# Batch 1 projected in three passes of fp32r parts, units of maxima between half products, a group's first values one step later, and the last residual behind a piece of w1

### Which function is being tuned?

```
x = x + tanh(g_xattn) * attention(layernorm(x), ctx)       # x: 4 x 512 x 256, 16 heads of 16
#   q, k, v = layernorm(x) @ w_qkv.T;  k and v get 512 rows of ctx ahead of their own 512
#   softmax(q k^T / 4) v, then @ w_proj.T + b_proj
x = x + tanh(g_ffn) * moe(layernorm(x))
#   8 experts of 256 -> 1024 -> 256 (gelu), top 2 by softmax(x @ router_w),
#   the first 256 tokens of each expert for each of the two choices, + bias
```

### Which lines change?

The products of batch 1 use w_qkv and the normalised rows cut in parts ahead of the steps: ScalarE makes w_qkv_hi (before, GpSimd made it in step 12), GpSimd w_qkv_lo, ScalarE xnT_hi and VectorE xnT_lo. On TensorE one unit stands behind every half product, where two stood behind a whole one. In the steps the first values of a group (both halves) are multiplied at its step 3, where the first half was at step 2. The routing of the batches 0 and 1 moves back by up to 11 steps. GpSimd's residual of the last batch stands behind its cut of w1 for the second expert, and not ahead of it. The tiles w_qkv and xnT get places of their own in memory.

```diff
@@ steps_at
-    if 2 <= c <= STEPS + 1:
+    if 2 <= c <= STEPS + 1 and s != 2:
+        if s == 3:
+            yield "values0", 0
         yield ("values0", "values1")[c % 2], (s // 2 - 1) % KT
-    if c == CUT_W_AT:
-        yield "cut_w", 0
-ROUTE_AT = {9: ["attn_t0"], 10: ["attn_t1"], 11: ["proj0"], 13: ["proj1"], 14: ["stats0"], 16: ["stats1"],
-            18: ["variance", "norm"], 24: ["x1_t0"], 25: ["x1_t1"], 27: ["router"], 28: ["router_t"], 30: ["top2"],
-            32: ["expert_of"], 33: ["softmax"], 34: ["ranks"], 36: ["gates"], 40: ["scatter0", "scatter1"], 51: ["residual"]}
+ROUTE_AT = {9: ["attn_t0"], 10: ["attn_t1"], 11: ["proj0"], 13: ["proj1"], 22: ["stats0"], 25: ["stats1"],
+            26: ["variance", "norm"], 35: ["x1_t0"], 36: ["x1_t1"], 38: ["router"], 39: ["router_t"], 40: ["top2"],
+            42: ["expert_of"], 43: ["softmax"], 44: ["ranks"], 46: ["gates"], 48: ["scatter0", "scatter1"],
+            57: ["residual"]}
@@ GpSimd
             pool.memset(v_ones[:, :, :, D:2 * D], 1.0)
+            pool.wait_ge(w_cut, 1)
+            pool.tensor_tensor(w_qkv_lo[:, :, :], w_qkv[:, :, :], w_qkv_hi[:, :, :].bitcast(F32),
+                               ALU.subtract).then_inc(w_cut, 1)
             cut_ctx(1)
...
                         elif what == "set_v":
-                            pool.wait_ge(pv_done, pv.at(-1 - 2 * KT))
+                            pool.wait_ge(pv_done, pv.at(-2 * KT))
...
                         elif what == "residual":
+                            if n == B - 1:
+                                cut_w1(1, 1)
                             hold(5)
                             rows = x_sb[:, n * QT:(n + 1) * QT, :]
                             pool.tensor_tensor(rows, rows, spread(bias_row, QT), ALU.add).then_inc(res_done, 1)
...
-            cut_w1(1, 1)
             pool.wait_ge(res_out, B * 16)
@@ ScalarE
             for n, m in enumerate((1, 3)):
                 act.wait_ge(qkv_ready, n + 3)
                 copy_qk(0, m, bank(4 + n)).then_inc(hi_done, 1)
+                if m == 1:
+                    act.wait_ge(w_in, 16)
+                    act.activation(w_qkv_hi[:, :, :], w_qkv[:, :, :], ACT.Copy).then_inc(w_cut, 1)
...
-                copy_xnT(k, bank(6 + k)).then_inc(xnT_done, 1)
+                act.activation(xnT_hi[:, k, :], bank(6 + k), ACT.Copy).then_inc(xnT_done, 1)
@@ VectorE
+            def cut_xnT(k):
+                dve.wait_ge(xnT_done, 2 + k + 1)
+                dve.tensor_tensor(xnT_lo[:, k, :], bank(6 + k), xnT_hi[:, k, :].bitcast(F32), ALU.subtract) \
+                    .then_inc(xnT_cut, 1)
...
             row_max(1)
+            row_max(2)
             cut_first(3, 5, 4)
-            for u in range(2, LEAD):
+            for u in range(3, LEAD):
                 row_max(u)
-                if u == 7:
+                if u in (7, 8):
+                    cut_xnT(u - 7)
+                if u == 12:
                     link(moments(others[QT:], lambda t: x_sb[:, t, :]))
-                if u == 9:
+                if u == 14:
                     variance(others, linked=False).then_inc(var_done, 1)
@@ TensorE
+            def qk_and_units(m, out):
+                for k in range(2):
+                    mm = pe.matmul(out, w_qkv[:, k, m * P:(m + 1) * P], xnT[:, k, :], start=(k == 0), stop=(k == 1))
+                    if k == 1:
+                        mm.then_inc(qkv_ready, 1)
+                    units(1)
+            def qk_parts_and_units(m, out):
+                for k in range(2):
+                    for i, (w, xn) in enumerate(parts_of(k)):
+                        if m == 0 and i == 2:
+                            pe.wait_ge(xnT_cut, k + 1)
+                        mm = pe.matmul(out, w[:, m * P:(m + 1) * P], xn, start=(k == 0 and i == 0),
+                                       stop=(k == 1 and i == 2))
+                    if k == 1:
+                        mm.then_inc(qkv_ready, 1)
+                    units(1)
...
-            product_qk(3, bank(5)).then_inc(qkv_ready, 1)
-            units(2)
-            for j in range(2):
-                product_v(j, bank(6 + j)).then_inc(qkv_ready, 1)
-                units(2)
+            qk_and_units(3, bank(5))
+            v_and_units(0, bank(6))
+            v_and_units(1, bank(7))
             pe.wait_ge(xn_done, 2)
-            pe.wait_ge(v_out, 2)
             for k in range(2):
+                pe.wait_ge(v_out, k + 1)
                 turn_x(k, bank(6 + k)).then_inc(xnT_ready, 1)
-            units(2)
+                units(1)
             pe.wait_ge(xnT_done, 4)
+            pe.wait_ge(w_cut, 2)
             for half in range(2):
                 pe.wait_ge(lo_done[half], 2)
-            for m in range(3):
-                if m == 2:
-                    pe.wait_ge(hi_done, 4 + 1)
-                product_qk(m, bank(4 + m % 2)).then_inc(qkv_ready, 1)
-                units(2)
-            units(1)
+            qk_parts_and_units(0, bank(4))
+            qk_parts_and_units(1, bank(5))
+            pe.wait_ge(hi_done, 4 + 1)
+            qk_parts_and_units(2, bank(4))
             pe.wait_ge(hi_done, 4 + 2)
-            product_qk(3, bank(5)).then_inc(qkv_ready, 1)
-            units(2)
+            qk_parts_and_units(3, bank(5))
             turn_max(0)
-            product_v(0, bank(6)).then_inc(qkv_ready, 1)
-            units(1)
-            pe.wait_ge(hi_done, 4 + 3)
-            for _ in range(2):
-                keep_busy(2, bank(4))
-                units(1)
+            v_parts_and_units(0, bank(6))
             pe.wait_ge(misc_free, 1)
-            product_v(1, bank(7)).then_inc(qkv_ready, 1)
+            v_parts_and_units(1, bank(7))
+            pe.wait_ge(hi_done, 4 + 3)
             for _ in range(LEAD - unit.n):
                 keep_busy(2, bank(4))
                 units(1)
```

More of the change, by code:

```diff
@@ L113 @@
 WEIGHTS_AT = 170
-CUT_W_AT = 12
-ROUTE_AT = {9: ["attn_t0"], 10: ["attn_t1"], 11: ["proj0"], 13: ["proj1"], 14: ["stats0"], 16: ["stats1"],
-            18: ["variance", "norm"], 24: ["x1_t0"], 25: ["x1_t1"], 27: ["router"], 28: ["router_t"], 30: ["top2"],
-            32: ["expert_of"], 33: ["softmax"], 34: ["ranks"], 36: ["gates"], 40: ["scatter0", "scatter1"], 51: ["residual"]}
+ROUTE_AT = {9: ["attn_t0"], 10: ["attn_t1"], 11: ["proj0"], 13: ["proj1"], 22: ["stats0"], 25: ["stats1"],
+            26: ["variance", "norm"], 35: ["x1_t0"], 36: ["x1_t1"], 38: ["router"], 39: ["router_t"], 40: ["top2"],
+            42: ["expert_of"], 43: ["softmax"], 44: ["ranks"], 46: ["gates"], 48: ["scatter0", "scatter1"],
+            57: ["residual"]}
 LATE_ROUTE_AT = {9: ["attn_t0"], 10: ["attn_t1"], 11: ["proj0"], 13: ["proj1"], 38: ["stats0", "stats1"],
@@ L201, in build @@
         with ExitStack() as early:
[L202 to L205, removed]
             w_qkv_lo = sb("w_qkv_lo", [P, 2, 3 * C], F32R, early)
             xnT_hi = sb("xnT_hi", [P, 2, T], F32R, early)
+            ctxk = sb("ctxk", [P, 2, T], F32, early)
         w1_raw = [sb("w1_raw0", [P, 2, F], F32)]
@@ L222, in build @@
         v_ones = sb("v_ones", [P, KT, H, 2 * D], F32, phase1)
+        with ExitStack() as early:
+            w_qkv = sb("w_qkv", [P, 2, 3 * C], F32, early)
+            xnT = sb("xnT", [P, 2, T], F32, early)
         o_t = sb("o_t", [P, T], F32, phase1)
@@ L308, in build @@
         xn_done, xnT_ready, xnT_done = sem("xn_done"), sem("xnT_ready"), sem("xnT_done")
-        w_cut, xn_hi = sem("w_qkv_cut"), sem("xn_hi")
+        w_cut, xn_hi, xnT_cut = sem("w_qkv_cut"), sem("xn_hi"), sem("xnT_cut")
         qkv_ready, hi_done, v_out = sem("qkv_ready"), sem("hi_done"), sem("v_out")
@@ L731, in steps @@
                             pv.step()
[L732 to L736, removed]
                         elif what == "bias_x":
@@ L1444, in parts_of @@
                 xn_whole, xn_low = xnT_hi[:, k, :], xnT_lo[:, k, :]
-                return [(whole, xn_whole), (whole, xn_low), (low, xn_whole)]
+                return [(whole, xn_whole), (low, xn_whole), (whole, xn_low)]
             def parts_qk(m, out):
@@ L1460, in parts_v, with v_parts_and_units, v_and_units @@
                 return mm
+            def qk_and_units(m, out):
[14 more added lines that the diff above has]
+                    units(1)
+            def v_parts_and_units(j, out):
+                terms = parts_of(0) + parts_of(1)
+                for t in range(2):
+                    at = slice((2 * j + t) * P, (2 * j + t + 1) * P)
+                    for i, (w, xn) in enumerate(terms):
+                        mm = pe.matmul(out[:, t * C:(t + 1) * C], xn[:, at], w[:, 2 * C:3 * C], start=(i == 0),
+                                       stop=(i == len(terms) - 1))
+                    if t == 1:
+                        mm.then_inc(qkv_ready, 1)
+                    units(1)
+            def v_and_units(j, out):
+                for t in range(2):
+                    for k in range(2):
```

(45 more changed lines are left out.)

### What did one profiled run look like?

The page is one execution under the profiler, slowest core; times in us unless marked ns, Lnnn a source line. Parts: engine busy times, 40 slices in busy tenths (PEclk is TensorE's granted clock), DMA queues, the critical chain, the costliest instruction groups (busy, mean ns, idle before and its releaser), DMA issues.

```text
span 673.3 us, 13077 instructions
## 1 busy us (share of the span) xinstructions
PE 640.1 (95%) x4986; PEld 383.0 (57%) x4986; DVE 483.6 (72%) x723; ACT 439.0 (65%) x783; POOL 270.5 (40%) x346
## 2 busy tenths in 40 slices
PE   8989999999999999999999999998699999999993
PEld 7536333334444334444334434466599899989983
DVE  7888999997788997778998895225835644654550
ACT  1423888887677887677887787764625744764550
POOL 6062636011351740260710320275845466347533
PEclk9999999999999999999999999999989999999998
DMA  7699669753129632119854000070554535545012
GB/s 255 222 174 222 201 110 198 134 111 58 63 89 143 144 71 33 64 66 121 216 117 54 1 2 2 9 242 16 179 127 133 167 65 149 164 114 126 9 18 31
DMA packets 49280, 74.42 MB, mean 111 GB/s; under 512 B 6796, under 2 KB 32501, under 8 KB 49224
## 3 DMA queue, kind: packets, MB, share of 16 engines
q1 hardware_dynamic: 42504, 64.05, 40.0%
q0 software_dynamic: 6720, 9.61, 7.2%
HBM read 46.86 MB, written 27.36 MB: 110 GB/s over the span
## 4 chain that ended last, share of the span: by engine, by line
PE 82%; DVE 9%; ACT 4%; issue 3%; POOL 1%; POOLq 0%; DVEq 0%
PE ps L1544 20%; PE ps L1564 18%; PE ps L1738 13%; PE ps L1750 12%; DVE mx L1101 3%; PE ps L1422 2%; PE ps L1382 2%; PE ps L1450 2%; PE ps L1608 2%; ACT pexp L927 2%; PE ps L1431 1%; DVE hid_lo L1333 1%; PE ps L1574 1%; PE ps L1437 1%; PE ps L1599 1%
## 5 line engine op out<-in xcount | busy, mean ns | idle before, releaser
L1101 DVE TENSOR_REDUCE mx<-ps 128x1 f32<-128x1024 f32 x256 | 310.7, 1223 | 34.6 <-PE ps L1382 33.3
L927 ACT ACTIVATE pexp<-ps 128x512 f32<-128x512 f32 x512 | 277.8, 596 | 52.7 <-PE ps L1544 45.6
L1544 PE MATMUL ps<-q,k 50*128 50x512 f32 x512 | 186.5, 443 | 2.4 <-DVE qk L1081 1.3
L1382 PE MATMUL ps<-k,q 48*128 48x512 f32 x512 | 183.5, 444 | 3.3 <-DVE mx L1101 3.3
L1564 PE MATMUL ps<-pexp,v_ones 128*32 128x256 f32 x2048 | 163.4, 391 | 3.8 <-ACT o_t L933 3.3
L1544 PEld LDWEIGHTS ps<-q,k 50*128 50x128 f32 x512 | 76.7, 184 | 91.4 <-ACT pexp L927 53.9
L1564 PEld LDWEIGHTS ps<-pexp,v_ones 128*32 128x32 f32 x2048 | 40.8, 107 | 95.4 <-issue 72.2
L999 ACT ACTIVATE hid<-ps 128x512 f32<-128x512 f32 x64 | 38.4, 600 | 75.5 <-PE ps L1738 69.0
L1382 PEld LDWEIGHTS ps<-k,q 48*128 48x128 f32 x512 | 75.6, 184 | 12.3 <-DVE mx L1101 7.9
L1750 PE MATMUL ps<-w_hi,hid_hi 128*128 128x256 f32 x256 | 74.2, 290 | 5.3 <-DVE hid_lo L1333 5.3
L1333 DVE TENSOR_TENSOR hid_lo<-hid,hid_hi 128x512 fp32r<-128x512 f32 x64 | 51.8, 812 | 36.7 <-ACT hid_hi L1001 36.7
(11 more groups left out here) (195 smaller groups left out, 840.3 us busy)
## 6 DMA issues: line engine op xcount, KB each, us to landing
w_raw<-w SPq DMA_DIRECT2D x16, 1024.0 KB, 7.5
k<-k_parts SPq DMA_DIRECT2D x90, 128.0 KB, 5.2
q<-q_parts SPq DMA_DIRECT2D x90, 64.0 KB, 4.8
xe<-slot_rows SPq DMA_DIRECT2D x9, 518.0 KB, 4.5
slot_rows<-empty SPq DMA_DIRECT2D x16, 259.0 KB, 4.5
ctxk<-ctx_kT SPq DMA_DIRECT2D x4, 512.0 KB, 7.3
v_stash<-ctx_v SPq DMA_DIRECT2D x4, 512.0 KB, 8.4
k_parts<-ctx_hi SPq DMA_DIRECT2D x4, 512.0 KB, 3.9
```

Of the source, the lines that this page charges most:

```text
L927: act.activation(buf[:, 2 * pair + j, :], scores_bank(st.n), ACT.Exp).then_inc(exp_done, 1)
L1101: dve.reduce_max(mx[:, u // SLOTS_PER_GROUP % 2, at:at + 1], bank(2 * (u % 2), 2).rearrange("p a t -> p (a t)"), AX_X).then_inc(max_done, 1)
L1382: mm = pe.matmul(bank(2 * (u % 2) + at), q6[rows, col, qt * P:(qt + 1) * P], k6[rows, col, at * 512:(at + 1) * 512], start=True, stop=True)
L1544: pe.matmul(scores_bank(st.n), k6[rows, col, kt * P:(kt + 1) * P], q6[rows, col, :], start=True, stop=True).then_inc(st_ready, 1)
```

### How fast was the old version?

| | |
|---|---|
| median of 3 runs (lowest to highest) | 675.08 us (674.89 to 675.95) |
| the profiled execution: its time, its span | 674.98 us, 673.3 us |
| TensorE busy | 640.1 us, 95% of the span |
| VectorE busy | 483.6 us, 72% |
| ScalarE busy | 439.0 us, 65% |
| GpSimd busy | 270.5 us, 40% |
| one row maximum on VectorE (line 1101), 256 of them | 1.223 us |
| TensorE waiting for VectorE's maxima (line 1382) | 3.3 us in all |
| TensorE's values waiting for ScalarE's copy of the output (line 1564) | 3.3 us in all |
| TensorE waiting for the low parts of the hidden rows (line 1750) | 5.3 us in all, longest 4.8 |
| stretch 21 to 61 us (the last of the projections and the units ahead of the steps) | TensorE busy 36.69 of 40.00 us |

### What happened to the run time?

Change in run time: -0.53%.

The changed kernel takes 671.35 us (670.98 to 671.48, 5 runs), the kernel before 674.89 us beside it. The ratio is 0.9947 with a 95% interval of 0.9935 to 0.9958: 3.5 us faster, where 11 were forecast and 669.0 was the upper bound of the range. In the experiments, one of five executions of the kernel with the routing put back and four of twelve of the one with plain products took some 13 us longer at a mean granted clock of 0.971 in place of 0.994, and the comparisons leave them out.

What follows compares the result with a forecast made beforehand. TensorE was taken to set the time ahead of the steps, with VectorE's maxima close behind, and to be the limit after the residual's move. The sum was 675.1 - 4 - 0 - 7.3 = 663.8 us, range 660.5 to 669.0.

Steps and rivals of the forecast that it cites:

- The residual of the last batch: Start of the experts: GpSimd's residual behind its cut of w1 saves 4.8 us idle and about 2.5 us half clock, 7.3 us.
- The steps: In the steps: the values' wait for the output's copy (3.3 us) becomes one on the score banks; no change, within 2 us.
- Ahead of the steps: Before the steps: six cheaper products give about 2.6 us, spread maxima most of 3.3 us, less lost overlap; 4 us off.
- The strongest way against it: Slower case: w1's cut still under the last subtraction, 0.4 us in each of 15 groups, interleaved units stall: 679 us; slower 0.04.

### Why was the prediction wrong?

The main cause of the measured outcome: the start of the experts gained 8.3 us and the stretch ahead of the steps 2.5, and the routing of two batches, moved to later steps, gave 6 to 7 us of it back. With the routing alone put back the kernel took 664.7 us, where the changed one took 671.35 and the forecast was 663.8. That these 664.7 us come so near to the forecast is in part luck: the gain ahead of the steps was forecast 1.5 us too large and the one at the experts 1.0 us too small.

- **The residual of the last batch: right in its mechanism, a little larger in size.** The prediction said that GpSimd's work on SBUF tiles holds back VectorE's subtractions of the hidden rows, that TensorE idles 4.8 us for them and then runs at half clock, which it put at 2.5 us, and that the exchange of the residual and the cut saves 7.3 us. The stretch from expert 0 to expert 1 got 8.3 us shorter (32.60 to 24.30): 5.1 us of idle time and 3.2 us of busy time at the half clock. The longest subtraction went from 5.52 us to 0.72, and the granted clock there from 0.50 to 1.00. With the exchange alone in the kernel before, the kernel took 667.99 us, 6.6 less; its profiled execution lost 1.2 us ahead of the steps to an early fall of the granted clock to 0.50, and the execution with the highest mean clock took 666.24. The forecast names two SBUF tiles on GpSimd's side each time; a hold is also seen beside an operation with one. In the kernel before with the residual as a multiplication of one tile, a subtraction still took 2.27 us, but the kernel took 669.67 us, 4.9 less, because the last subtraction then ended ahead of the cut of w1 (480.44 against 481.51). By the Trainium skill, SBUF — State Buffer, section "SBUF: two separate sides", the two engines have one port pair in common that is an exclusive lock for the whole instruction of whichever starts first, and this holds between a vector operation with two SBUF inputs and a GpSimd operation that reads SBUF. The runs agree in that either form of the residual held a subtraction (3.62 us with two operands, 2.27 with one). They differ in that the held subtraction's record starts first (477.06 against 477.69, and 476.95 against 477.61), and in that the shorter hold ended before the operation's own record did (479.22 against 480.42); the measurement decides, as far as the records' times are exact.

- **The steps: the step that failed.** The prediction counted "no change, within 2 us" for the steps. It looked at the values alone, whose wait for the copy of the output it saw turn into one on the ring of score banks, and left the moved routing, which the diff shows, without a term. The steps took 6.9 us more. On the values it was right: with them alone put back the kernel took 671.15 us, the same, and the second score of a group's step 3 starts 0.5 us late behind ScalarE's exponential. The routing is what costs. In a plain step TensorE needs 1.23 us and VectorE 1.22 for its maximum; there is no slack. At its old steps 14 to 18 of a batch the moments and the variance lay beside the projection of a later batch, in steps of up to 2.85 us, and cost nothing. Moved to the steps 22 to 26 they come between maxima, as the timelines of VectorE and then TensorE of the changed kernel show:

```profile
191.35 0.14 DVE L1031 COPY held<-held 128x1 f32<-128x1 f32 x1
191.41 0.74 DVE L1040 BATCH_NORM_STATS2 stats<-x_sb 128x6 f32<-128x256 f32 x2
192.19 1.22 DVE L1109 TENSOR_REDUCE mx<-ps 128x1 f32<-128x1024 f32 x1
193.33 0.14 DVE L1031 COPY held<-held 128x1 f32<-128x1 f32 x1
193.39 0.37 DVE L1047 BATCH_NORM_AGGREGATE meanvar<-stats 128x2 f32<-128x6 f32 x4
...
194.07 4.61 DVE L1109 TENSOR_REDUCE mx<-ps 128x1 f32<-128x1024 f32 x4
...
194.69 0.49 PE L1589 MATMUL ps<-q,k 50*128 50x512 f32 x1
195.34 0.50 PE L1393 MATMUL ps<-k,q 48*128 48x512 f32 x1 [0.16 <-DVE mx L1109]
195.35 0.50 PE L1589 MATMUL ps<-q,k 50*128 50x512 f32 x1
...
196.57 0.49 PE L1589 MATMUL ps<-q,k 50*128 50x512 f32 x1
196.58 0.50 PE L1393 MATMUL ps<-k,q 48*128 48x512 f32 x1
```

A score and a unit (the matmuls of a row maximum) start together where nothing waits (196.57 and 196.58); the kernel places them on different rows of TensorE's array. At 194.69 the score starts alone, and its unit comes 0.65 us later, when VectorE's late maximum has freed the banks. The profile counts 0.16 us of this as a wait: the score ahead of it is busy for most of the time. So the loss appears as busy time of TensorE (2.7 of the 2.9 us that each of the two batches loses) and hardly in the list of waits. With only the moments and the variance back at their old steps, and TensorE's part of the routing left late, 3.3 us came back (668.07 us): the groups of sixteen steps that had held this work, 5 and 9, got 1.46 us shorter each, where the work itself is 2.4 us of VectorE's time. The rest, 3.4 us between that kernel and the one with all of the routing back, sits in the groups 6 and 10 (26.72 for 23.23 us, of which 1.86 stood in group 5 at the old steps; 1.6 us are lost). There VectorE's choice of experts stands in plain steps in the same way, and TensorE's timeline of the changed kernel shows the same picture, beside one wait of another kind:

```profile
215.47 0.33 PE L1707 MATMUL ps<-ident,o_t 128*128 128x128 f32 x1 [0.42 <-ACT neg_m L840]
...
225.51 0.49 PE L1589 MATMUL ps<-q,k 50*128 50x512 f32 x1
226.14 0.50 PE L1393 MATMUL ps<-k,q 48*128 48x512 f32 x1
```

At 225.51 a score stands alone again, and its unit comes 0.63 us later. At 215.47 the router's transpose waits 0.42 us for ScalarE, since its late step is now that of the turn of the maxima; neither the kernel before nor the one with all of the routing back has this wait. No run isolated the shares of the two.

- **Ahead of the steps: the size was off.** The prediction gave 4 us: 2.6 from cheaper products and most of 3.3 us of waits for maxima, less what lost overlap costs. The steps start 2.5 us earlier. It took a product in parts as one run of six matmuls, 1.5 us for 1.98 (six times that difference is 2.8 or 2.9 and not 2.6); split in two with units between, a half costs 0.90 us (34.86 to 35.76) and a plain half 1.06 (34.93 to 35.99), so the twelve halves give 1.9 us. That is by how much later the steps start in the changed kernel with plain products between the units (60.67 for 58.80), and it takes some 2 us more. The waits for the maxima did go (0.3 us are left ahead of the steps), but only 0.6 us of it arrived: with plain products the interleaving alone started the steps at 60.67 us, for 61.27 before. This is small but above the spread: kernels with the same work ahead of the steps start them at 61.21 and 61.27, or at 58.80 to 59.02, where the clock stays at 1.00. The rest went into the lost pairs: units in a row cost half of what they cost one by one, as two units stood in 0.67 us before and each takes 0.66 alone.

- **The strongest way against it** was drawn with three parts: the cut of w1 under the last subtraction, 0.4 us in each group for the step without values, and stalled units. The first and the last did not come about, the second cost 0.08 us in a plain group, and what did cost the time was outside the list.

### What carries over to other kernels?

Give every hunk of a diff its own term, and price work that moves between steps on the engine that has the least slack in the steps it moves to: where VectorE and TensorE need 1.22 and 1.23 us of a step, 2.4 us of further work on VectorE cost 1.5 us of the kernel's time. Follow a change by the length of stretches and not by the list of waits; a lost overlap of two matmuls is counted as busy time. And where one engine's usual 0.7 us takes 3 or 5, look first at what GpSimd does at that moment; letting the two operations miss each other was worth 8 us, since TensorE also ran at half its clock behind the idle time.

### What did the runs show of the hardware?

- With the residual as a multiplication, a cast of 128x4 elements from SBUF to SBUF, 0.16 us alone, took 3.84 us while GpSimd subtracted SBUF tiles in two operations (482.49 to 486.33, GpSimd 481.51 to 486.30), although it has one operand only. In the changed kernel the same cast took 0.59 us under the same subtractions: it ended at 487.70, as the first of the two ended at 487.67. VectorE's maxima and evictions from PSUM kept their time in such stretches (0.47 us for an eviction at 487.62, under the cut of w1 of the changed kernel; 1.21 to 1.23 us for the maxima under GpSimd's operations in the steps). By the Trainium skill, SBUF — State Buffer, section "SBUF: two separate sides", vector operations in a mode that uses both ports are locked out too; the held cast would agree with that if it runs in such a mode, which no run here shows.
- In the kernel before, a subtraction that by its record began at 477.06, 0.6 us ahead of GpSimd's residual at 477.69, was held all the same until 480.68.
- TensorE ran its matmuls 0.21 us apart for about 6 us after an idle time of 4.8 us, at a granted clock of 0.50, and 0.12 apart at 1.00. A shorter lull did not act alike each time: from 40 to 46 us, where its longest wait was 1.4 us, it was busy for 4.04 of 6.00 us in the kernel before, and the clock stayed at 1.00; with the exchange of the residual alone it was busy for 4.24 of them, and the clock fell to 0.50 from 47.6 to 51.0.
- A half product in three passes of parts of 512 columns costs 0.90 us between units on other rows of the array, where such matmuls in a row start 0.23 apart (35.20 to 35.43). The other 0.2 us stand at the two changes to and from a unit (34.86 to 35.20 and 35.43 to 35.76).
